# A mixture-of-experts tail: the fourth shared group moved ahead of the expert blocks, late low halves moved to VectorE

### Which function is being tuned?

```python
def _L0_ffn_ref(hidden_states, router_w, gate_up_proj, down_proj, shared_gate_w, shared_up_w, shared_down_w):
    x = hidden_states.reshape(-1, H)                       # 2048 tokens x 256
    logits = x @ router_w.T
    top_vals, top_idx = jax.lax.top_k(logits, TOP_K)       # TOP_K = 1 of E = 8
    scores = jnp.full_like(logits, -jnp.inf)
    scores = scores.at[jnp.arange(T)[:, None], top_idx].set(top_vals)
    scores = jax.nn.sigmoid(scores)
    xr = x[None, :, :] * scores.T[:, :, None]
    gate_up = jnp.einsum('eth,ehf->etf', xr, gate_up_proj)
    gate, up = jnp.split(gate_up, 2, axis=-1)
    routed = jnp.einsum('etf,efh->eth', up * jax.nn.silu(gate), down_proj)
    shared = jax.nn.silu(x @ shared_gate_w) * (x @ shared_up_w) @ shared_down_w
    return (shared + routed.sum(axis=0)).reshape(orig_shape)
# x = x + tanh(g_ffn) * ffn(layernorm(x))
```

### What does the change do?

All four shared groups stand ahead of the blocks (steps 0 to 15), and the blocks are the last steps. The low halves of the shared units from step 6 on are computed by VectorE instead of GpSimd, with a semaphore of their own; GpSimd keeps those of steps 0 to 5, then issues the scatters and, when all blocks' results are stored, the gathers. The adds of the gathered rows and the stores of all four groups come last.

```diff
--- before.py
+++ after.py
@@ -1257,9 +1257,7 @@
 NB = TT + E - 1
 
 
-SHARED_FIRST = 3
-STEPS = [("shared", r, c) for r in range(SHARED_FIRST) for c in range(FC)] + [("block", j, 0) for j in range(NB)]\
-    + [("shared", r, c) for r in range(SHARED_FIRST, NG) for c in range(FC)]
+STEPS = [("shared", r, c) for r in range(NG) for c in range(FC)] + [("block", j, 0) for j in range(NB)]
 NS = len(STEPS)
 
 
@@ -1359,6 +1357,7 @@
         h_made = sem("e_h_made")
         h_hi_done = sem("e_h_hi_done")
         h_split = sem("e_h_split")
+        h_split_late = sem("e_h_split_late")
         hT_done = sem("e_hT_done")
         b_split = sem("e_b_split")
         down_done = sem("e_down_done")
@@ -1370,12 +1369,15 @@
         stored = sem("e_stored")
 
         NORM_STEPS = 1 + MOMENT_STEPS + 1
+        SCATTER_STEP = 6
         shared_before = [sum(1 for kind, _, _ in STEPS[:s] if kind == "shared") for s in range(NS + 1)]
 
         def wait_split(engine, s):
 
-            if STEPS[s][0] == "shared":
+            if STEPS[s][0] == "shared" and s < SCATTER_STEP:
                 engine.wait_ge(h_split, shared_before[s] + 1)
+            elif STEPS[s][0] == "shared":
+                engine.wait_ge(h_split_late, shared_before[s] + 1 - SCATTER_STEP)
             else:
                 engine.wait_ge(b_split, STEPS[s][1] + 1)
 
@@ -1411,10 +1413,7 @@
                         sp.wait_ge(y_taken, j + 1)
                         sp.dma_start(y_slots[j * P:(j + 1) * P, :], yb[:, j % 2, :]).then_inc(yb_stored[j % 2], 16)
                 for r in range(NG):
-                    if r < SHARED_FIRST:
-                        sp.wait_ge(y_added, r + 1)
-                    else:
-                        sp.wait_ge(group_taken, r + 1)
+                    sp.wait_ge(y_added, r + 1)
                     sp.dma_start(out[r * (TG // ST):(r + 1) * (TG // ST)].rearrange("b (t p) n -> p (b t) n", p=P),
                                  xs[:, r * TG:(r + 1) * TG]).then_inc(stored, 16)
                 sp.wait_ge(stored, 16 * NG)
@@ -1475,7 +1474,7 @@
                     n = STEPS[s][1]
                     pe.wait_ge(h_made, s + 1)
                     if n == 0:
-                        pe.wait_ge(group_taken, SHARED_FIRST)
+                        pe.wait_ge(group_taken, NG)
                     else:
                         pe.wait_ge(b_split, n)
                     for m in range(FC):
@@ -1488,12 +1487,8 @@
                     wait_split(pe, s)
                     if kind == "shared":
                         if c == 0:
-                            if 0 < n < SHARED_FIRST:
+                            if n:
                                 pe.wait_ge(group_taken, n)
-                            elif n:
-                                pe.wait_ge(group_taken, n)
-                                pe.wait_ge(y_taken, NB)
-                                pe.wait_ge(b_split, NB)
                         for t in range(TG):
                             for i in range(3):
                                 last = nc.tensor.matmul(acc[:, t, :], (h_hi, h_hi, h_lo)[i][:, s % 2, t * P:(t + 1) * P],
@@ -1572,6 +1567,7 @@
                         gate_up(ahead)
                     if STEPS[s][0] == "shared":
                         down(s)
+                down(NS - 1)
 
             @block.scalar
             def _(act):
@@ -1631,9 +1627,10 @@
                     if ahead < NS and STEPS[ahead][0] == "block" and STEPS[ahead][1] + 1 < NB:
                         block_hi(STEPS[ahead][1] + 1)
                     if s >= 1 and STEPS[s - 1][0] == "block":
-                        if s == 1 + SHARED_FIRST * FC:
+                        if s == 1 + NG * FC:
                             act.wait_ge(gate_done, 1)
                         take_block(s - 1)
+                take_block(NS - 1)
 
             @block.vector
             def _(dve):
@@ -1679,13 +1676,16 @@
                     dve.wait_ge(h_hi_done, s + 1)
                     nc.vector.tensor_tensor(h_lo[:, s % 2, :], hT, h_hi[:, s % 2, :], ALU.subtract).then_inc(b_split, 1)
 
+                def shared_lo(s):
+                    dve.wait_ge(h_hi_done, s + 1)
+                    nc.vector.tensor_tensor(h_lo[:, s % 2, :], h_f[:, s % 2, :], h_hi[:, s % 2, :], ALU.subtract)\
+                        .then_inc(h_split_late, 1)
+
                 def take_group(r, s):
 
                     dve.wait_ge(down_done, s + 1)
                     if r == 0:
                         dve.wait_ge(gate_done, 1)
-                    if r == NG - 1:
-                        dve.wait_ge(y_added, NG)
                     x = xs[:, r * TG:(r + 1) * TG]
                     ins = nc.vector.scalar_tensor_tensor(out=x, in0=acc[:], scalar=gate[:, 1:2], in1=x, op0=ALU.mult, op1=ALU.add)
                     ins.then_inc(group_taken, 1)
@@ -1693,8 +1693,7 @@
                 def add_routed(r):
 
                     dve.wait_ge(gathered[r], 16 * TG)
-                    if r < SHARED_FIRST:
-                        dve.wait_ge(group_taken, r + 1)
+                    dve.wait_ge(group_taken, r + 1)
                     x = xs[:, r * TG:(r + 1) * TG]
                     nc.vector.tensor_tensor(x, x, xn[:, r * TG:(r + 1) * TG], ALU.add).then_inc(y_added, 1)
 
@@ -1770,6 +1769,8 @@
                         assign()
                     if s >= 1 and STEPS[s - 1][0] == "shared" and STEPS[s - 1][2] == FC - 1:
                         take_group(STEPS[s - 1][1], s - 1)
+                    if STEPS[s][0] == "shared" and s >= SCATTER_STEP:
+                        shared_lo(s)
                     if STEPS[s][0] == "block":
                         if s + 1 < NS:
                             hidden(s + 1)
@@ -1781,7 +1782,6 @@
                         block_lo(STEPS[ahead][1] + 1)
                 for r in range(NG):
                     add_routed(r)
-                take_group(NG - 1, NS - 1)
 
             @block.gpsimd
             def _(pool):
@@ -1808,21 +1808,20 @@
                                         pattern=[[-1, P]], channel_multiplier=1).then_inc(tables_made, 1)
 
                 for s in range(NS):
-                    if STEPS[s][0] == "shared":
+                    if s < SCATTER_STEP:
                         hidden_lo(s)
-                    if s == 6:
+                    if s == SCATTER_STEP:
                         pool.wait_ge(slot_done, 1)
                         for t in range(TT):
                             pool.wait_ge(xr_done, t + 1)
                             nc.gpsimd.indirect_dma_start(out=x_slots, out_offset=bass.IndirectOffsetOnAxis(ap=slot[:, t:t + 1], axis=0),
                                                          in_=xn[:, t, :], in_offset=None).then_inc(scattered, 16)
-                    if s == NS - FC:
-                        pool.wait_ge(yb_stored[0], 16 * ((NB + 1) // 2))
-                        pool.wait_ge(yb_stored[1], 16 * (NB // 2))
-                        for t in range(TT):
-                            nc.gpsimd.indirect_dma_start(out=xn[:, t, :], out_offset=None, in_=y_slots,
-                                                         in_offset=bass.IndirectOffsetOnAxis(ap=slot[:, t:t + 1], axis=0))\
-                                .then_inc(gathered[t // TG], 16)
+                pool.wait_ge(yb_stored[0], 16 * ((NB + 1) // 2))
+                pool.wait_ge(yb_stored[1], 16 * (NB // 2))
+                for t in range(TT):
+                    nc.gpsimd.indirect_dma_start(out=xn[:, t, :], out_offset=None, in_=y_slots,
+                                                 in_offset=bass.IndirectOffsetOnAxis(ap=slot[:, t:t + 1], axis=0))\
+                        .then_inc(gathered[t // TG], 16)
 
 
 def program(nc, a, out):
```

### What does the profiler show before the change?

One profiled execution on the slowest core, in us unless ns is written; L12 is line 12 of the kernel. 1 busy time (PEld: TensorE's weight loads), 2 busy tenths in 40 slices (PEclk: granted clock), 3 DMA queues, 4 the chain that ended last, 5 costly groups with the idle time before them and its releaser, 6 DMA issues. The chain is left out here.

```text
span 3731.2 us, 82053 instructions
## 1 busy us (share of the span) xinstructions
PE 2969.6 (80%) x27075; PEld 2192.3 (59%) x27075; DVE 2747.9 (74%) x7358; ACT 2343.0 (63%) x6360; POOL 1321.9 (35%) x1445
## 2 busy tenths in 40 slices
PE   0578878788878878788878878788878879888677
PEld 0356656566656656566656656566656656666454
DVE  6687786878777786877777776877777787777523
ACT  0467766677657766676757766676757766777222
POOL 2133343334323343334423343334423343334222
PEclk9899989999989999999899989999999989999799
DMA  5000001000000001000000001000000000000512
GB/s 193 29 16 17 9 25 35 17 14 21 19 29 16 12 25 35 10 15 25 19 24 17 16 25 35 9 17 22 23 24 17 17 25 22 17 17 14 183 57 77
DMA packets 81361, 115.59 MB, mean 31 GB/s; under 512 B 7328, under 2 KB 67616, under 8 KB 80160
## 3 DMA queue, kind: packets, MB, share of 16 engines
q1 hardware_dynamic: 79392, 105.86, 8.9%
q0 software_dynamic: 1536, 4.20, 0.3%
HBM read 83.54 MB, written 26.49 MB: 29 GB/s over the span
## 5 line engine op out<-in xcount | busy, mean ns | idle before, releaser
L1117 POOL TENSOR_TENSOR p_lo<-p_f,p_hi 128x512 f16<-128x512 f32 x448 | 527.0, 1176 | 1646.5 <-ACT p_hi L752 1646.5
L641 PE MATMUL o_ps<-v_hi,p_hi 128*128 128x129 f16 (+1 forms) x3840 | 752.8, 230 | 11.5 <-DVE yo L990 10.4
L643 PE MATMUL o_ps<-v_hi,p_lo 128*128 128x129 f16 (+1 forms) x3840 | 750.8, 230 | 0.0
L642 PE MATMUL o_ps<-v_lo,p_hi 128*128 128x128 f16 (+1 forms) x3840 | 749.9, 229 | 0.0
L751 ACT ACTIVATE p_f<-score 128x512 f32<-128x512 f32 (+1 forms) x960 | 575.1, 599 | 199.4 <-PE score L622 181.2
L752 ACT ACTIVATE p_hi<-score 128x512 f16<-128x512 f32 (+1 forms) x960 | 579.6, 604 | 0.0
L908 DVE TENSOR_REDUCE mx<-work 128x1 f32<-128x802 f32 x512 | 488.6, 986 | 48.9 <-PE work L571 47.1
L977 DVE TENSOR_TENSOR p_lo<-p_f,p_hi 128x512 f16<-128x512 f32 (+1 forms) x512 | 370.3, 723 | 130.2 <-ACT p_hi L752 122.5
L551 PE MATMUL work<-wkv_hi,ctx_hi 128*128 128x256 f16 (+1 forms) x1664 | 456.5, 274 | 11.0 <-DVE v_lo L880 6.8
L551 PE MATMUL work<-wkv_lo,ctx_hi 128*128 128x256 f16 (+1 forms) x1664 | 454.7, 273 | 0.0
L551 PE MATMUL work<-wkv_hi,ctx_lo 128*128 128x256 f16 (+1 forms) x1664 | 454.6, 273 | 0.0
(11 more groups left out here) (259 smaller groups left out, 6813.3 us busy)
## 6 DMA issues: line engine op xcount, KB each, us to landing
smooth<-inv_smooth SPq DMA_DIRECT2D x64, 256.0 KB, 3.4
piece<-in_w_experts SPq DMA_DIRECT2D x64, 216.0 KB, 3.1
ctx_in<-in_ctxT SPq DMA_DIRECT2D x16, 800.5 KB, 4.7
w_split<-piece_hi SPq DMA_DIRECT2D x64, 108.0 KB, 2.7
w_split<-piece_lo SPq DMA_DIRECT2D x64, 108.0 KB, 3.0
w_stage<-in_w_self SPq DMA_DIRECT2D x8, 768.0 KB, 6.8
ew_hi<-w_split SPq DMA_DIRECT2D x1, 6048.0 KB, 24.8
ew_lo<-w_split SPq DMA_DIRECT2D x1, 6048.0 KB, 41.3
```

Source lines behind the costliest of these rows:

```text
L641: nc.tensor.matmul(o, ph, v_hi[0:r, ap, k, :], start=first and j in (0, 3), stop=False, skip_group_check=True)
L642: nc.tensor.matmul(o[:, 0:D], ph, v_lo[0:r, ap, k, :], start=False, stop=False, skip_group_check=True)
L643: last = nc.tensor.matmul(o, pl, v_hi[0:r, ap, k, :], start=False, stop=final, skip_group_check=True)
L1117: nc.gpsimd.tensor_tensor(p_lo[0:r, m % RING, :], p_f[0:r, m % RING, :], p_hi[0:r, m % RING, :], ALU.subtract).then_inc(plo_pool, 1)
```

### What were the times without the change?

| | us |
|---|---|
| median of 3 runs | 3734.28 (3729.08 to 3734.39) |
| the profiled execution's own time | 3732.99 |
| its span in the trace | 3731.2 |
| TensorE busy | 2969.6 (80%) |
| VectorE busy | 2747.9 (74%) |
| ScalarE busy | 2343.0 (63%) |
| GpSimd busy | 1321.9 (35%) |

### What did the forecast say?

TensorE was taken to set the pace over the last 240 us, except in two holes made by GpSimd. Gains of about 3 + 4.7 + 6.2 = 14 us took the median from 3734.3 to about 3720.5 us, range 3714 to 3727.

### What happened to the run time?

Change in run time: -0.34%.

| | before | after |
|---|---|---|
| median | 3733.01 us (7 runs, 3729.08 to 3734.39) | 3720.97 us (7 runs, 3714.79 to 3723.47) |
| the profiled execution's own time, its span | 3732.99, 3731.2 us | 3722.68, 3719.6 us |

After over before is 0.9966, 95% interval 0.9956 to 0.9977: 12.0 us less between the medians.

The account below looks back on a forecast made before the run.

Parts of the forecast that it names:

- The two holes: In the last 240 us GpSimd stalls TensorE: unit 7's product waits 16.9 us behind scatters; later work waits for sixteen gathers.
- The hole at the scatters: At unit 7's product: four moved units, 15.6 us, fill the wait and the slow product behind it goes; gain about 3 us.
- The end of the blocks: Last blocks' products: two gate/up groups (5.2 us) no longer stand between, last turn and split lie bare; net gain 4.7 us.
- Gathers unchanged: After the last block's product: copy, store and gathers keep their 22.3 us, so the gathers end near 3710.8.
- Tail: From the last gather to the end: only landing, an add and 3.2 us remain, so 12.7 us become 6.5.
- The other side: Through 103 us of blocks TensorE gets 0.83 of its clock, adding 21 us, about 3741 us; held unlikely, slower given 0.04.

### Why was the prediction right, and what carried the gain?

Forecast were 3720.5 us, between 3714 and 3727, and faster; measured are 3720.97 us against 3733.01 us. The two holes and their causes were as forecast. That the number came within 0.5 us is partly luck: the gain was forecast 2 us too large (14 against 12.0), and the time before, then known from three runs, was taken 1.3 us too long (3734.3 against 3733.01). The two errors offset each other.

**The main cause.** The gain comes from VectorE taking the late low halves from GpSimd, which is held by the scatters and gathers: in the kernel before, TensorE waited 16.9 us for a low half that stood behind sixteen scatters. With that alone, in the old order, the kernel took 3721.95 us (ratio to before 0.9969, the change itself 0.9966). With the new order alone it took 3739.12 us, slower than before (1.0015, 1.0006 to 1.0025). Most of the gain is the hole at the scatters: with only the low halves of steps 6 to 11 on VectorE it took 3724.57 us (0.9978). With only those of the fourth group there, behind the gathers, it took 3729.78 us (0.9996, 0.9986 to 1.0005), which by itself is not clear of noise; its trace, counted from the writing of the slot numbers, was 3.6 us shorter.

**What the order is worth.** With GpSimd still in the way it costs 6.2 us by the trace: the four units of 3.90 us stand bare ahead of the blocks (+15.5), and the blocks' end (3.8 us less), the gathers (0.6 more) and the tail (6.2 less) return 9.4. With VectorE making the low halves no worth of it can be told from noise: 3720.97 against 3721.95 us, each known to about 4 us to either side. The old order then has a wait of 7.7 us for the first block's rows and a product slowed by 2.4 us (5.19 instead of 2.76); the new one fills these 10 us with work of 15.6 us, starts the blocks 5.0 us later, and gets 5.5 us back from there to the end.

**The steps of the forecast, one by one**, by the profiled executions, counted from the slot numbers' writing:

- *The hole at the scatters, about 3 us.* Said was that four units of 3.90 us fill 17.0 us and that the slow matmuls behind the wait go. The first turning of a block's hidden values through `acc` came 3.0 us earlier (44.0 against 47.0). Right: the units followed each other every 3.90 us, and the down product behind the wait took 1.31 instead of 2.74 us.
- *The end of the blocks, 4.7 us.* Said was that two gate/up products (5.2 us) leave the queue there and that the last turn and split lie bare. Measured from first turn to first gather: 103.4 instead of 107.2 us, 3.8 us. The direction was right, the size 0.9 us too large. The two products did leave, but with nothing behind the last blocks TensorE waits 0.4 us for a low half and 0.8 us for the copy of the result before it (`e_yb`), which the forecast counted only in part.
- *Gathers unchanged.* From the first one's issue to the last's they took 19.6 us instead of 18.8, 0.8 us more; the forecast missed that three of them now run beside VectorE's adds (see below).
- *Tail, 12.7 to 6.5 us.* Said was that only the last landing, an add and the store remain. From the end of the last gather's issue, 3718.5 to 3731.2 before, and 3713.0 to 3719.6 = 6.6 us after. Right; landing 3.10 us from issue where 2.8 was said, add 1.23 us where 1.5 was said, then 3.2 us to the end.
- *The other side, a clock of 0.83 in the blocks because TensorE no longer rests.* Granted were 1.00 through the blocks before and 1.00 through those after (101 us). It did not occur.

The sum, 3.0 + 3.8 - 0.8 + 6.1 = 12.1 us, was forecast as 14; most of the difference is the end of the blocks (0.9) and the gathers (0.8). The span fell by 11.6, as the attention part happened to take 0.5 us more.

The product slowed by the clock stands in the run in the old order with steps 6 to 11 on VectorE: after 7.6 us without work TensorE was granted 0.52 of its clock, near its lower level of 1.2 GHz, and twelve matmuls took 5.25 instead of 2.76 us. The Trainium skill, "TensorE: Matmul & The Clock Gate", section "The HAM clock gate", says that an idle TensorE falls to 1.2 GHz and a busy one runs at 2.4 GHz; the rows agree.

### What carries over to other kernels?

An engine that issues a long train of DMAs must not also hold a link in another engine's chain: here one subtraction of 1.2 us behind sixteen scatters cost TensorE 17 us, and moving the ten late subtractions to an engine with room gave, without the new order, as much as the whole change (0.9969 against 0.9966). Before reordering stages to hide such a hole, remove the queueing that makes it, and then ask what the order still buys; here it cost 6.2 us without that and bought nothing sure with it. When work is moved in front of a stage, add its full length less the idle time that it really fills.

### What did the hardware show that was not expected?

An indirect DMA's issue on GpSimd takes longer when it starts while VectorE runs an operation with both inputs in SBUF. Timeline of the kernel after (start, duration, engine, line, operation):

```profile
3703.90 0.95 POOL L1822 DMA_INDIRECT e_xn<-y_slots,e_slot  x1 [0.30 <-issue]
3704.41 1.22 DVE L1698 TENSOR_TENSOR e_x<-e_x,e_xn 128x1024 f32<-128x1024 f32 x1 [4.16 <-DMA e_xn<-y_slots,e_slot]
3705.15 1.31 POOL L1822 DMA_INDIRECT e_xn<-y_slots,e_slot  x1 [0.30 <-issue]
3706.76 0.95 POOL L1822 DMA_INDIRECT e_xn<-y_slots,e_slot  x1 [0.30 <-issue]
```

The gather that started 0.48 us before the add's end took 1.31 us, 0.36 more than its neighbours of 0.95; the one that was already under way when the add began took no more. The same holds for the other two adds that a gather met (started 0.23 and 0.36 us before the add's end, 0.10 and 0.24 us longer) and at the scatters that started beside a low half:

```profile
3549.39 0.69 DVE L1681 TENSOR_TENSOR e_h_lo<-e_h_f,e_h_hi 128x512 f16<-128x512 f32 x1 [0.76 <-ACT e_h_hi L1594]
```

```profile
3549.51 1.41 POOL L1817 DMA_INDIRECT x_slots<-e_xn,e_slot  x1 [0.30 <-issue]
```

This one started 0.57 us before the low half's end and took 0.44 us more than the usual 0.97. In each case the excess is what is left of VectorE's operation less 0.13 us, as if GpSimd had to read the slots early in its issue and could not until VectorE was done. The longest one fits too: in the old order with the late low halves on VectorE, a gather that started 0.72 us before an add's end took 1.55 us.

An operation with one input in PSUM did not do it. The scatter ahead of the slow one started 0.40 us before the end of such a multiplication (`gu` lies in PSUM) and took 0.97 us:

```profile
3547.95 0.68 DVE L1673 TENSOR_TENSOR e_h_f<-e_silu,gu 128x512 f32<-128x512 f32 x1
```

```profile
3548.23 0.97 POOL L1817 DMA_INDIRECT x_slots<-e_xn,e_slot  x1 [0.30 <-issue]
```

In the kernel before, where VectorE ran only one such multiplication beside the gathers, all sixteen took 0.94 to 0.99 us. The Trainium skill, "SBUF — State Buffer", section "Who interferes with whom", says that a VectorE instruction with two SBUF inputs contends with a GpSimd instruction that reads SBUF; the rows agree. The same section infers that descriptor generation is spared by such operations; for the issue of these indirect DMAs the rows show otherwise, and the measurement decides. No run here varied this by itself, so the mechanism is argued from coincidences in time; its price was small: the sixteen gathers took 0.8 us longer in the kernel after.
